# Mask and row maximum of the first attention's softmax in one VectorE instruction per head, and the context in 32-column tiles

## The edit

The mask matmuls and their fp8 view of the mask are gone; scores are plain matmuls that start and stop by themselves. The queries are scaled by -1/(8 * 2^53) in place of 1/8, the mask tile holds 1 where there is no edge and 0 where there is one, and per head one VectorE instruction computes (score + mask) * 2^53, writes it back to S and takes its minimum as the bias of the exponential, whose scale becomes -1. Each bank of S has a semaphore of its own for this (`d_mT[0]`, `d_mT[1]`). The context matmuls write 32 partitions each in place of 64. In the step string of VectorE each `att_max@v` becomes `att_max0@v att_max1@v` in the same place; nothing else in any order changes.

```diff
-NEG = -9000000000000000.0
+FAR = 2.0 ** 53
+QSCALE = -DH ** -0.5 / FAR
...
             def scores(v):
-                if v == 0:
-                    pe.wait_ge(d_consts, 1)
-                if v == 0 or v == 2:
-                    pe.wait_ge(d_nota, v // 2 + 1)
                 pe.wait_ge(a_q01, v + 1)
                 pe.wait_ge(a_k01, v + 1)
                 pe.wait_ge(a_qk2, v + 1)
-                for b in range(2):
-                    if v > 0:
+                if v > 0:
+                    for b in range(2):
                         pe.wait_ge(a_ptT[b], v)
-                    mm(S[:, b * 512:b * 512 + D], negib[:, :],
-                       not_adjacent[:, v % GRAPHS, :].unsqueeze(1).to_broadcast([128, 3, 128]), start=True, stop=False)
                 for f in range(KT):
                     for b in range(2):
                         done = mm(S4[:, b, f, :], qT[64 * b:64 * b + 64, v // 2 % NQ, f, v % 2, :],
-                                  kT[64 * b:64 * b + 64, v // 2 % NQ, f, v % 2, :], start=False, stop=(f == KT - 1))
+                                  kT[64 * b:64 * b + 64, v // 2 % NQ, f, v % 2, :], start=True, stop=True)
                 done.then_inc(p_s, 1)
...
                 for f in range(KT):
-                    for b in range(2):
-                        a = 2 * f + b
-                        done = mm(ps[64 * b:64 * b + 64, f * 128:(f + 1) * 128], va[:, v % NVA, a * DH:(a + 1) * DH],
-                                  ptT[:, 3 * b + f, :], start=True, stop=True)
+                    for c in range(4):
+                        n = f * 128 + 32 * c
+                        done = mm(ps[32 * c:32 * c + 32, f * 128:(f + 1) * 128], va[:, v % NVA, n:n + 32],
+                                  ptT[:, 3 * (c // 2) + f, :], start=True, stop=True)
                 done.then_inc(p_ctx, 1)
...
             def att_exp(v, b):
-                act.wait_ge(d_mT, v + 1)
+                act.wait_ge(d_mT[b], v + 1)
                 for s in range(3 * b, 3 * b + 3):
-                    done = av(pT[:, s, :], S4[:, b, s % 3, :], ACT.Exp, bias=mT[:, s:s + 1], accum_out=lT[:, s:s + 1])
+                    done = av(pT[:, s, :], S4[:, b, s % 3, :], ACT.Exp, bias=mT[:, s:s + 1], scale=-1.0,
+                              accum_out=lT[:, s:s + 1])
                 done.then_inc(a_eT[b], 1)
...
             def masks(c):
...
-                vec.tensor_scalar(not_adjacent[:, part, :], nota[:, part, :], -1.0, 1.0, ALU.mult, ALU.add,
-                                  saturate=False).then_inc(d_nota, 1)
+                vec.tensor_scalar(nota[:, part, :], nota[:, part, :], 0.0, None, ALU.is_equal).then_inc(d_nota, 1)
...
-            def att_max(v):
+            def att_max(v, b):
+
+                if v == 0 or v == 2:
+                    dve.wait_ge(d_nota, v // 2 + 1)
                 dve.wait_ge(p_s, v + 1)
-                vec.tensor_reduce(mT[:, :].rearrange("p (b j) -> p b j", b=2), S4, AX.X, ALU.max, negate=True).then_inc(d_mT, 1)
+                for s in range(3 * b, 3 * b + 3):
+                    s_ = S4[:, b, s % 3, :]
+                    done = vec.tensor_tensor_reduce(s_, s_, nota[:, v % GRAPHS, :], FAR, 3.0e38, ALU.add, ALU.min,
+                                                    mT[:, s:s + 1])
+                done.then_inc(d_mT[b], 1)
```

More of the change, by code:

```diff
@@ L207 @@
 blank_tile@0 weight_low@0 x_T_low@0 x_T_low@1 scale_bq@0 constants@0 weight_low@1 masks@0 masks@1 x_T_low@2 x_T_low@3
-weight_low@2 att_max@0 v_bias@0 weight_low@3 att_reciprocal@0 v_bias@1 v_bias@2 selectors@0 context_low@0 att_max@1
+weight_low@2 att_max0@0 att_max1@0 v_bias@0 weight_low@3 att_reciprocal@0 v_bias@1 v_bias@2 selectors@0 context_low@0 att_max0@1 att_max1@1
 weight_low@4 weight_low@5 att_reciprocal@1 att_sum@0 x_T_low@4 att_stats@0 x_T_low@5 att_mean_var@0 v_bias@3
-att_norm@0 x_T_low@6 x_T_low@7 v_bias@4 y_T_low@0 context_low@1 att_max@2 h_bias@0 gate_bias@0 att_reciprocal@2
+att_norm@0 x_T_low@6 x_T_low@7 v_bias@4 y_T_low@0 context_low@1 att_max0@2 att_max1@2 h_bias@0 gate_bias@0 att_reciprocal@2
@@ L211 @@
 src_dst_terms@0 att_sum@1 src_dst_out@0 att_stats@1 att_mean_var@1 att_norm@1 x_T_low@8 mask2@0 y_T_low@1 mask1@0
-context_low@2 gat_max1@0 mask0@0 gat_max2@0 gat_max0@0 att_max@3 h_bias@1 gate_bias@1 src_dst_terms@1 att_sum@2
+context_low@2 gat_max1@0 mask0@0 gat_max2@0 gat_max0@0 att_max0@3 att_max1@3 h_bias@1 gate_bias@1 src_dst_terms@1 att_sum@2
 att_stats@2 att_mean_var@2 att_norm@2 att_reciprocal@3 gat_reciprocal@0 src_dst_out@1 mask0@1 gat_divide@0 gat_max0@1
-y_T_low@2 elu@0 mask1@1 elu_less_y@0 gat_max1@1 context_low@3 mask2@1 att_max@4 gat_max2@1 h_bias@2 gat_stats@0
+y_T_low@2 elu@0 mask1@1 elu_less_y@0 gat_max1@1 context_low@3 mask2@1 att_max0@4 att_max1@4 gat_max2@1 h_bias@2 gat_stats@0
@@ L219 @@
 gat_max1@3 gat_max0@3 gat_divide@2 att_sum@4 mask2@3 elu@2 att_stats@4 elu_less_y@2 att_mean_var@4 gat_max2@3
-att_max@6 context_low@5 att_norm@4 gat_stats@2 gat_mean_var@2 v_bias@7 att_reciprocal@6 y_T_low@4 gat_norm@2 att_sum@5
+att_max0@6 att_max1@6 context_low@5 att_norm@4 gat_stats@2 gat_mean_var@2 v_bias@7 att_reciprocal@6 y_T_low@4 gat_norm@2 att_sum@5
 att_stats@5 weight_low@6 h_bias@4 att_mean_var@5 gat_reciprocal@3 x_T_low@11 gate_bias@4 src_dst_terms@4 att_norm@5
-weight_low@7 gat_divide@3 src_dst_out@4 v_bias@8 y_T_low@5 context_low@6 elu@3 x_T_low@12 elu_less_y@3 att_max@7
+weight_low@7 gat_divide@3 src_dst_out@4 v_bias@8 y_T_low@5 context_low@6 elu@3 x_T_low@12 elu_less_y@3 att_max0@7 att_max1@7
@@ L223 @@
 h_bias@5 gate_bias@5 src_dst_terms@5 att_reciprocal@7 att_sum@6 att_stats@6 mask2@4 mask1@4 mask0@4 gat_max1@4
-gat_max0@4 gat_stats@3 att_mean_var@6 gat_max2@4 src_dst_out@5 gat_mean_var@3 att_norm@6 gat_norm@3 mask1@5 att_max@8
+gat_max0@4 gat_stats@3 att_mean_var@6 gat_max2@4 src_dst_out@5 gat_mean_var@3 att_norm@6 gat_norm@3 mask1@5 att_max0@8 att_max1@8
 y_T_low@6 context_low@7 gat_max1@5 gat_reciprocal@4 mask0@5 gat_max0@5 h_bias@6 att_reciprocal@8 gate_bias@6
@@ L228 @@
 gat_max1@6 gat_mean_var@4 mask0@6 gat_max2@6 gat_max0@6 gat_norm@4 h_bias@7 gat_divide@5 src_dst_terms@7 gate_bias@7
-elu@5 x_T_low@14 elu_less_y@5 att_sum@8 gat_reciprocal@6 att_stats@8 src_dst_out@7 att_mean_var@8 att_max@9 att_norm@8
+elu@5 x_T_low@14 elu_less_y@5 att_sum@8 gat_reciprocal@6 att_stats@8 src_dst_out@7 att_mean_var@8 att_max0@9 att_max1@9 att_norm@8
 gat_stats@5 gat_mean_var@5 y_T_low@8 att_reciprocal@9 gat_norm@5 gat_divide@6 mask1@7 mask0@7 gat_max1@7 gat_max0@7
 elu@6 h_bias@8 elu_less_y@6 gate_bias@8 src_dst_terms@8 mask2@7 gat_max2@7 src_dst_out@8 context_low@9 gat_stats@6
-gat_mean_var@6 att_max@10 gat_norm@6 att_sum@9 gat_reciprocal@7 att_stats@9 att_mean_var@9 att_reciprocal@10
+gat_mean_var@6 att_max0@10 att_max1@10 gat_norm@6 att_sum@9 gat_reciprocal@7 att_stats@9 att_mean_var@9 att_reciprocal@10
@@ L233 @@
 att_norm@9 mask1@8 mask2@8 gat_max1@8 y_T_low@9 mask0@8 gat_max2@8 gat_max0@8 gat_divide@7 x_T_low@15 h_bias@9
-v_bias@11 elu@7 att_max@11 src_dst_terms@9 elu_less_y@7 gate_bias@9 gat_reciprocal@8 context_low@10 v_bias@12
+v_bias@11 elu@7 att_max0@11 att_max1@11 src_dst_terms@9 elu_less_y@7 gate_bias@9 gat_reciprocal@8 context_low@10 v_bias@12
 att_reciprocal@11 src_dst_out@9 gat_stats@7 gat_mean_var@7 att_sum@10 gat_norm@7 att_stats@10 gat_divide@8
 att_mean_var@10 elu@8 att_norm@10 elu_less_y@8 mask1@9 gat_max1@9 mask0@9 mask2@9 gat_max0@9 y_T_low@10 gat_max2@9
-gat_stats@8 context_low@11 gat_mean_var@8 att_max@12 gat_norm@8 h_bias@10 gate_bias@10 src_dst_terms@10
+gat_stats@8 context_low@11 gat_mean_var@8 att_max0@12 att_max1@12 gat_norm@8 h_bias@10 gate_bias@10 src_dst_terms@10
@@ L242 @@
 weight_low@10 y_T_low@12 gat_divide@10 mask1@11 mask0@11 gat_max1@11 gat_max0@11 elu@10 h_bias@12 elu_less_y@10
-mask2@11 src_dst_terms@12 context_low@13 gat_max2@11 att_max@14 src_dst_out@12 gate_bias@12 gat_stats@10 x_T_low@16
+mask2@11 src_dst_terms@12 context_low@13 gat_max2@11 att_max0@14 att_max1@14 src_dst_out@12 gate_bias@12 gat_stats@10 x_T_low@16
 att_sum@13 gat_mean_var@9 gat_mean_var@10 att_stats@13 att_reciprocal@14 att_mean_var@13 gat_norm@9 v_bias@16
 att_norm@13 mask2@12 gat_norm@10 mask1@12 y_T_low@13 gat_max1@12 mask0@12 gat_max2@12 gat_max0@12 gat_reciprocal@11
-x_T_low@17 h_bias@13 gat_divide@11 att_max@15 src_dst_terms@13 elu@11 elu_less_y@11 gate_bias@13 context_low@14
+x_T_low@17 h_bias@13 gat_divide@11 att_max0@15 att_max1@15 src_dst_terms@13 elu@11 elu_less_y@11 gate_bias@13 context_low@14
@@ L251 @@
 att_mean_var@15 v_bias@17 v_bias@18 att_norm@15 gat_divide@13 x_T_low@19 mask2@14 y_T_low@15 context_low@16 mask1@14
-mask0@14 gat_max1@14 gat_max0@14 gat_max2@14 h_bias@15 elu@13 gate_bias@15 elu_less_y@13 src_dst_terms@15 att_max@17
+mask0@14 gat_max1@14 gat_max0@14 gat_max2@14 h_bias@15 elu@13 gate_bias@15 elu_less_y@13 src_dst_terms@15 att_max0@17 att_max1@17
 gat_reciprocal@14 gat_stats@13 gat_mean_var@13 gat_norm@13 src_dst_out@15 att_reciprocal@17 att_sum@16 gat_divide@14
```

(40 more changed lines are left out.)

15 lines of the change are left out of this document (7 added, 8 removed).

## The program it belongs to

```python
q, k, v = heads(x @ Wq + bq), heads(x @ Wk + bk), heads(x @ Wv + bv)
scores = einsum('bhqd,bhkd->bhqk', q, k) / sqrt(64)
bias   = where(adj, 0.0, -9e15)[:, None]
probs  = softmax(scores + bias, axis=-1)
ctx    = einsum('bhqk,bhkd->bhqd', probs, v)
x = layernorm(x + ctx @ Wf + bf)
```

## The kernel as it stood

| | before |
|---|---|
| time, median of 3 | 591.58 us (590.68 to 643.76) |
| profiled execution: span (its own device time is not recorded apart; the times above stand beside it) | 591.4 us (cores 586.4 to 591.4) |
| TensorE matmul busy | 559.7 us (95%) |
| TensorE weight load busy | 496.0 us (84%) |
| VectorE busy | 458.5 us (78%), 891 instructions |
| ScalarE busy | 477.6 us (81%), 1741 instructions |
| GpSimd busy | 308.3 us (52%) |
| granted TensorE clock, mean of the core | 0.992 |
| chain that ended last | TensorE 48%, VectorE 19%, ScalarE 14%, issue 11%, GpSimd 5%, DMA 2% |

### One profiled run, no edit

One profiled execution on the slowest core, in us unless ns is written; L12 is line 12 of the kernel. 1 busy time (PEld: TensorE's weight loads), 2 busy tenths in 40 slices (PEclk: granted clock), 3 DMA queues, 4 the chain that ended last, 5 costly groups with the idle time before them and its releaser, 6 DMA issues.

```text
span 591.4 us, 15229 instructions; the slowest of 8 cores (586.4 to 591.4 us)
## 1 busy us (share of the span) xinstructions
PE 559.7 (95%) x4995; PEld 496.0 (84%) x4995; DVE 458.5 (78%) x891; ACT 477.6 (81%) x1741; POOL 308.3 (52%) x486
## 2 busy tenths in 40 slices
PE   8899999999999998999999999999999999999983
PEld 8799987789888787779888888988888898987862
DVE  1566778797897888996888878787978878788883
ACT  3455797978989977998888888889888888888882
POOL 0044355576556564665645564654655565555543
PEclk9899999999999999999999999999999999999997
DMA  8802101541010102010001000000001000000000
GB/s 203 262 2 68 32 11 55 216 122 42 15 43 15 29 29 69 15 43 28 28 2 43 16 29 29 29 29 16 28 16 42 16 28 29 16 16 15 17 16 28
DMA packets 15549, 26.42 MB, mean 45 GB/s; under 512 B 3056, under 2 KB 13552, under 8 KB 15472
## 3 DMA queue, kind: packets, MB, share of 16 engines
q1 hardware_dynamic: 15040, 23.68, 13.1%
q10 hardware_dynamic: 432, 1.77, 1.1%
HBM read 18.85 MB, written 6.29 MB: 43 GB/s over the span
## 4 chain that ended last, share of the span: by engine, by line
PE 48%; DVE 19%; ACT 14%; issue 11%; POOL 5%; DMA 2%; DVEq 0%; SPq 0%; POOLq 0%; ACTq 0%
PE W L586 7%; PE W L588 6%; PE W L587 6%; ACT L L894 5%; PE W L746 4%; DVE W L1066 3%; ACT pT L846 3%; DVE mG L1075 3%; PE S L666 3%; PE W L687 2%; PE W L760 2%; PE W L577 2%; PE W L597 2%; DMA ident<-in_c_ident 2%; PE W L579 2%
## 5 line engine op out<-in xcount | busy, mean ns | idle before, releaser
L894 ACT ACTIVATE L<-W,mG 128x128 f32<-128x128 f32 x384 | 138.6, 393 | 10.7 <-DVE mG L1075 10.3
L1172 POOL TENSOR_TENSOR hw<-th,rows 128x768 f32<-128x768 f32 x32 | 59.3, 1852 | 92.4 <-ACT th L878 88.9
L894 ACT ACTIVATION_READ_ACCUMULATOR L<-W,mG 128x1 f32 x384 | 89.3, 232 | 0.0
L1156 POOL TENSOR_TENSOR pT<-pT,rT 128x384 f32<-128x384 f32 x64 | 56.6, 898 | 55.3 <-DVE rT L993 55.3
L1066 DVE COPY_PREDICATED_SCALAR W<-nota,masked 128x512 f32 x96 | 69.9, 745 | 12.1 <-ACT W L883 12.0
L846 ACT ACTIVATE pT<-S,mT 128x128 f32<-128x128 f32 x192 | 70.3, 410 | 6.3 <-DVE mT L988 6.3
L902 ACT ACTIVATE ptG<-W 128x512 f32<-128x512 f32 x96 | 60.3, 641 | 7.1 <-PE W L746 7.1
L1075 DVE TENSOR_REDUCE mG<-W 128x4 f32<-128x512 f32 x96 | 63.9, 682 | 0.4
L746 PE MATMUL W<-ident,L 128*128 128x128 f32 x384 | 57.2, 276 | 4.1 <-issue 2.0
L883 ACT ACTIVATE W<-W 128x512 f32<-128x512 f32 x96 | 55.3, 601 | 4.0 <-PE W L736 3.9
L1201 POOL TENSOR_TENSOR tail<-gate,tail 128x384 f32<-128x384 f32 x32 | 32.5, 1014 | 43.1 <-DVE tail L1101 43.1
(11 more groups left out here) (166 smaller groups left out, 1905.5 us busy)
## 6 DMA issues: line engine op xcount, KB each, us to landing
x<-in_x SPq DMA_DIRECT2D x16, 192.0 KB, 2.4
mid<-tail SPq DMA_DIRECT2D x16, 192.0 KB, 1.9
x<-mid SPq DMA_DIRECT2D x16, 192.0 KB, 2.3
out<-tail SPq DMA_DIRECT2D x16, 192.0 KB, 1.9
xT<-in_xT SPq DMA_DIRECT2D x13, 192.0 KB, 2.7
ws<-in_L_gnn_Wf SPq DMA_DIRECT2D x2, 576.0 KB, 7.8
ws<-in_L_gnn_W SPq DMA_DIRECT2D x2, 576.0 KB, 6.7
ws<-in_L_gnn_H_w SPq DMA_DIRECT2D x2, 576.0 KB, 4.4
```

The costliest lines, as they stand in the source:

```text
L894: done = av(L[:, v % NL, a, :], bank[f"logits{t}", v][:, i * 128:(i + 1) * 128], ACT.Exp, bias=mG[:, v % NG, a:a + 1], accum_out=lG[:, v % ...
L1156: g.tensor_tensor(p_, p_, bc(rT[:, 3 * b:3 * b + 3], 128), ALU.mult).then_inc(g_pn[b], 1)
L1172: g.tensor_tensor(hw[:, :, :], th[:, :].unsqueeze(1).to_broadcast([128, 2, D]), wsd[:, half(v), :].rearrange("p (s n) -> p s n", s=2), ALU ...
```

## Timing with the edit

Run time went up by 0.66%.

The changed kernel takes 595.6 us (median of 4, 595.38 to 596.17) against 591.58 us before (median of 3, 590.68 to 593.67); the ratio is 1.0066, 95% interval 1.0048 to 1.0084. It is slower by 4 us, clear of the noise and far inside 2%. The forecast was 595.0 us, 3.4 us more than before.

What follows compares the result with a forecast made beforehand. It took TensorE and a loop through the other engines to bind at once. VectorE's 0.9 us less 0.6 us slack left 0.3 us per pair, 5 us over 16; 591.6 + 5, less a little in start and tail, gave 595 us, range 580 to 611.

Steps and rivals of the forecast that it cites:

- +5 us in the steady pairs of units: Loss left after slack: 0.9 - 0.6 = 0.3 us per pair, over 16 pairs 5 us.
- added time per unit: VectorE's one maximum of 0.95 us becomes six instructions of 1.8 us: about 0.9 us more per unit, 29 us in all.
- 0.6 us of slack: Between VectorE's norm ending at 397.28 us and the transposes that need it, starting at 397.88 us.
- some 0.2 us for 128 columns: Time of one 128-column VectorE instruction on PSUM, taken from about 0.47 us for 384 columns.
- 0.1 us for the read-out: What reading out the minimum may add to each of VectorE's six instructions.
- in start and tail where VectorE is idle: At the run's two ends: a little is taken off 591.6 + 5, giving 595 us.
- 0.43 us by which TensorE would be early: TensorE arrives earlier without a unit's two mask matmuls; this is taken off the slack before the norm's transposes.
- The context in 32-column tiles: Context matmuls on TensorE: splitting twelve 64-column records, 0.81 us, into 32-column tiles costs nothing.
- In the second unit of a pair: There the first exponentials need only half of the maxima, which hides VectorE's added time.
- The other side of the forecast: Instruction little above 0.2 us, VectorE's addition fits its slack, TensorE's 14 us nearly whole: 579 us; chance of faster 0.13.
- The 34.3 us that the prediction gave a pair: Length of one pair of units in the steady chain of waits, half of it TensorE back to back.
- Its 610 us for a read-out as dear as the instruction: Slow case: reading out the minimum costs as much as VectorE's instruction itself, 610 us; chance of slower 0.27.

## Review

### Why the prediction was right

The prediction gave 595.0 us, 3.4 us more than before, from +5 us in the steady pairs of units (two units share the projections of queries and keys, and the order of work repeats with them) less a little elsewhere. Measured were 595.6 us, 4 us more, a ratio of 1.0066. The direction holds, and so does the reason in outline: VectorE's longer maxima outweigh what TensorE saves. That the size came so close is luck in good part. The prediction's added time per unit was too large, its wait was not the one that binds, and the loss lies mostly where it expected none. With the measured 0.58 us in place of its 0.9 us, its own sum (what is added less 0.6 us of slack) would leave no loss at all.

**The main cause.** The six masked maxima hold VectorE 1.45 us per unit where one reduction held it 0.87 us, and they lie on a path (norm, maxima, exponentials, tanh, GpSimd's product and division, transposes) that was only some 0.4 us shorter than TensorE's. With the six put back to one reduction and the mask left out altogether, the kernel took 588.8 us; with the six it takes 595.6 us, so they cost 6.8 us. TensorE's saving is 14 us of matmuls. Without the longer maxima it returns 3.3 to 3.7 us (588.8 against 592.2 us before on the same chip, and by the ratio), and with them 1.7 us (with two matmuls of the same size put back in each unit the kernel took 597.3 us).

**What a unit of the addition costs.** The prediction took 1.8 us for the six and 0.9 us more per unit, from "some 0.2 us for 128 columns" and 0.1 us for the read-out. The trace has 0.25 us from head to head, the read-out (0.14 us) running beside the next head, and 0.58 us more per unit, 1.45 us against 0.87. VectorE's busy time rose by 13.9 us and not by 29. The Trainium skill, "VectorE: DVE Perf Modes", section "The TRN2 errata — SBUF-src ops pay a fixed extra latency per instruction", gives VectorE 120 cycles and one per column at 0.96 GHz for PSUM to SBUF, and says that many small tiles pay the latency each. For 128 columns that is 0.26 us as an estimate. The trace has 0.25 us from start to start, for an instruction that writes back to PSUM; for 384 columns the same row gives 0.53 us as an estimate and the trace 0.47 us, so the trace agrees only roughly. Its section "Two Vector instructions with no wait between them" counts an instruction that writes out its accumulator as two, which these records show.

**Where the loss is.** The prediction put 0.3 us on each of 16 pairs and took off a little "in start and tail where VectorE is idle". As means over the eight cores, the six steady pairs of the second round are longer by 0.1 us each, 0.6 us in all; the first round from unit 1 to 16 lost 1.5 us, the start up to unit 1 lost 1.0 us and the stretch from unit 28 to 31 lost 1.05 us. So half of the loss lies in start and tail, and the term that should have lowered the sum is what raised it. From the norm of unit 0 to that of unit 1 on core 0 it was 14.02 us before, 14.66 us after, 14.63 us with the two matmuls put back, and 14.03 us with one reduction and no mask, so the added 0.6 us comes through there whole. From unit 28 to 31 it was 39.77, 40.82, 40.84 and 39.73 us in the same four kernels, so that loss too is VectorE's addition and not TensorE's. An engine with idle time around a step does not hide the step if others wait for it. The time up to unit 1 differs by up to 5 us between the cores of one trace (55.70 to 60.62 us before), so its 1.0 us is less certain than the rest.

**Which wait binds.** The prediction looked at the transposes of the norm's result and a slack of 0.6 us less the 0.43 us by which TensorE would be early. VectorE's norm did come 0.3 us later (396.90 against 396.60 us), but those transposes start at 397.79 us, 0.09 us earlier than before. Most of TensorE's lead of 0.46 us was gone by then: its gate projection needs a bank of PSUM that a VectorE step behind the maxima must have read, and starts 0.10 us earlier than before. That wait does not set the pair, though: with that step put ahead of the maxima it disappeared and the pairs grew. What binds is the step behind the norm's transposes: the transposes of the probabilities, which wait for GpSimd's second division, 0.31 us later than before. When the maxima were made to start 0.47 us later in six even units of the second round, every pair grew by 0.47 us; when they started 0.39 us earlier, by putting one 0.39 us instruction behind them, every pair shrank by 0.26 us, until TensorE's path took over. The same move in the kernel before changed nothing (ratio 1.0001).

**An order that was not tried.** In the even units ScalarE takes the exponentials of bank 1 first, while VectorE makes the minima of bank 0 first, so the two semaphores bring nothing there: the first exponentials wait 0.26 us for the sixth minimum and start at 390.15 us, where they started at 389.80 before. With the maxima 0.39 us earlier they started as early as before, counted from the norm that begins the pair, and the pair fell to 33.51 us. Making the minima of bank 1 first in the even units should by estimate do the same without any other move; it was not run.

**What held.** The context in 32-column tiles is free: with 64 columns again the kernel took 595.6 us. In the second unit of a pair the exponentials start as before (409.03 against 409.04 us): ScalarE takes bank 0 first there, whose minima are read out by 408.43 us, and comes to it only at 409.03. The sixth minimum comes at 409.18 us, so the halves save at most 0.15 us there. The other side of the forecast, a cheap instruction and TensorE's 14 us back for 579 us, has its first half nearly true (0.25 us per head) and still does not come: even with the added instructions gone the kernel stays at 588.8 us. Nor was all of it to be expected, since the mask matmuls stood on the chain only once per pair, for 7 us and not 14.

The 34.3 us that the prediction gave a pair was read off the chain between unlike pieces; from one statistics instruction (L1007) to the same a pair later it is 33.72 us (380.99 to 414.71). Its 610 us for a read-out as dear as the instruction does not follow from its other terms: 0.4 us per head makes 1.5 us more per unit and 0.9 us per pair, 606 us.

### What to carry to other kernels

An engine at 98% busy can share its bound with a path through the others that is a few tenths of a microsecond shorter; here its savings then returned a quarter. Before work is moved from it, follow the path from the place where the work lands to the next point where both meet, and compare the two arrivals there. An order that was fixed for the old durations keeps an early result waiting: here the scores came 0.46 us earlier and VectorE came to them at the same time as before, until the maxima were moved ahead of one short instruction. And where one step is split into parts with a signal each, the parts should be made in the order in which the next engine takes them: here one engine made bank 0 first and the other wanted bank 1 first, and the split gave nothing.

### What the runs showed of the hardware

The masked minimum over 128 columns of PSUM appears as an instruction of 0.29 to 0.33 us and a read-out of 0.14 us, and the next one starts 0.25 us after it; a first guess that adds the read-out to the instruction is too high. Sixty-four and 32 columns of output in the context's matmuls take the same total, 0.81 us in twelve records and 0.79 us in 24: twice the records, each half as wide, in no more time. The Trainium skill, "TensorEngine Tiling (Array Packing)", section "Key Properties", says that different tiles can load weights and multiply in parallel. The trace agrees in that twice as many tiles, half as wide, are through in the same time. The mean of 276 ns for one record of this form (L681) does not show it alone, as the full-width transposes overlap in the records too (three of L667 in 0.33 us, at a mean of 277 ns).
